# A two-layer graph kernel: second and third product regrouped into units of one PSUM bank by four tiles, layer norm one group ahead, loops unrolled

### What is the reference?

```
x_spec = adj^T @ x                                        # first product
y      = layernorm(x + adj @ (exp(-evals * t) * x_spec))  # second product
d      = rowsum(adj) ** -0.5   (0 where infinite)
h      = d[:, None] * (adj @ (d[:, None] * y))            # third product
out    = layernorm(y + h @ W.T + b)
```

### What does the change do?

- **Passes 1 and 2** are done in units of one bank by four tiles. A unit still is 1.05 MB, one ACT, one DVE instruction and 12 matmuls, but all 12 go to one bank, and the units of the last group of four tiles end bank after bank. `adj_t` is laid out by the host so that a unit is one contiguous block. Pass 0 keeps its units of one tile by four banks. The stationary parts are made four tiles at once.
- **Between passes** the copy, the transposes and the reading of a bank happen between the products of the next bank (`between`).
- **Layer norm** before pass 2: ACT writes normed rows times d for the next group of four tiles into `scaled` (`scale`), from which the stationary parts are made, and then normalises `nodes` (`normalise`). DVE makes var_eps, shift and the scales by d; POOL only the power of -0.5.
- **Nothing is retained**: each pass loads its 64 units. The reload of x is issued within the stream of loads, in two parts. x and the output are laid out by partition, x is loaded in 8 parts in pass 0. The first stationary part no longer stands behind the exponential, which goes behind unit 4.
- **Buffers**: raw 10 units (16 before), high 6 (4), low 5 (2), stat 2 groups of four tiles (4 tiles), evac 3 (2).
- All loops are written out.

```diff
-    RAW = 8
...
-    HIGHS = 4
-    LOWS = 2
+    RAWS = 10
+    HIGHS = 6
+    LOWS = 5
+    STATS = 2
+    EVACS = 3
...
+                if u == PASS + LAST:
+                    reload_x(0)
+                if u == PASS + LAST + RAWS:
+                    reload_x(1)
+                load(u)
...
+            def scale(g):
+                act.wait_ge(scales_ready, g + 1)
+                if g:
+                    act.wait_ge(stat_ready, 2 * GROUPS + g)
+                for m in range(GROUP):
+                    last = act.activation(scaled[:, m, :], nodes[:, g * GROUP + m, :], ACT.Identity,
+                                          bias=d_shift[:, g, m:m + 1], scale=d_rstd[:, g, m:m + 1])
+                last.then_inc(scaled_ready, 1)
+                act.wait_ge(scaled_ready, g + 1)
+                stat_high_part(2 * GROUPS + g)
...
+            for k in range(BANKS):
+                evacuate(BANKS + k)
+                if k == 3:
+                    scale(0)
+                if k == 5:
+                    normalise(0).then_inc(normed, 1)
+                split_high(PASS + LAST + HIGHS + k)
+            for u in range(2 * PASS + HIGHS, 2 * PASS + LAST + HIGHS):
+                split_high(u)
+                g = (u - 2 * PASS) // BANKS + 1
+                if g < GROUPS and u % BANKS == 6:
+                    scale(g)
+                if g < GROUPS and u % BANKS == 7:
+                    normalise(g).then_inc(normed, 1)
...
+            def bank_products(u, between=None):
...
+                for m in range(GROUP):
+                    cols = slice(m * BANK, (m + 1) * BANK)
+                    pe.matmul(psum[k][:, :], s_high[:, m, :], a_high[:, cols], start=False, stop=False)
+                if between:
+                    between()
+                pe.wait_ge(low_ready, u + 1)
...
-                pool.tensor_scalar(minus_mean[:, n, :], moments[:, n, :, 0], -1.0, None, ALU.mult)
-                pool.tensor_scalar(var_eps[:, n, :], moments[:, n, :, 1], EPS, None, ALU.add)
-                pool.drain()
-                pool.tensor_tensor(rstd[:, n, :], var_eps[:, n, :], minus_half[:, 0:GROUP], ALU.pow)
-                pool.drain()
-                pool.tensor_tensor(shift[:, n, :], minus_mean[:, n, :], rstd[:, n, :], ALU.mult)\
-                    .then_inc(rstd_ready, 1)
+            for c in range(NORMS):
+                pool.wait_ge(var_ready, c + 1)
+                pool.tensor_tensor(rstd[:, c, :], var_eps[:, c, :], minus_half[:, 0:GROUP], ALU.pow)\
+                    .then_inc(rstd_ready, 1)
...
+            for u in range(2 * PASS + LOWS, UNITS):
+                split_low(u)
+                h = (u - 2 * PASS) // BANKS
+                g = h + 1
+                if u % BANKS == 1 and 1 < g < GROUPS:
+                    row_stats(g)
+                if u % BANKS == (5 if g == 1 else 4) and g < GROUPS:
+                    scales(g)
+                if u % BANKS == 5:
+                    add_bias(h)
+                if u % BANKS == 7 and g < GROUPS:
+                    stat_low_part(2 * GROUPS + g)
...
+            for k in range(BANKS):
+                add_layer(k)
+                if k:
+                    scales(GROUPS + k - 1)
+                row_stats(GROUPS + k)
+            scales(NORMS - 1)
```

More of the change, by code:

```diff
@@ L153, in loop, with tiles_of, per_tile @@
[L153 to L161, removed]
+        def tiles_of(g):
+            return slice(g * GROUP, (g + 1) * GROUP)
+        def per_tile(row, g):
+            return row[:, tiles_of(g)].unsqueeze(2).broadcast_to([P, GROUP, C])
@@ L163, in _, with group_tiles @@
+        def group_tiles(ap):
+            return ap.rearrange("p (m c) -> p m c", m=GROUP)
         @block.sync
         def _(sp):
[L165 to L171, removed]
@@ L263, in normalise @@
-            def normalise(c, k, start=0, end=GROUP):
-                act.wait_ge(rstd_ready, c + 1)
-                for m in range(start, end):
-                    rows = nodes[:, k * GROUP + m, :]
-                    last = act.activation(rows, rows, ACT.Identity, bias=shift[:, c % NORMS, m:m + 1],
-                                          scale=rstd[:, c % NORMS, m:m + 1])
-                return last
-            act.wait_ge(x_loaded, 16)
-            peeled(0, GROUP, RAW, lambda i, m, j: split_tile(0, i, m, j))
@@ new lines, in _ @@
+            stat_high_part(0)
+            for u in range(PASS):
+                split_high(u)
+                if u == 4:
+                    act.wait_ge(decay_step, 2)
+                    act.activation(coefs[:, :], decay[:, :], ACT.Exp).then_inc(coefs_ready, 1)
+                if u % BANKS == 5 and u // BANKS + 1 < GROUPS:
+                    stat_high_part(u // BANKS + 1)
+            split_high(PASS)
+            split_high(PASS + 1)
+            split_high(PASS + 2)
+            evacuate(0)
@@ L323, in products, with last_row_bank @@
+            def last_row_bank(k):
+                h, q = divmod(k, HALF_BANKS)
+                u = PASS - HALVES + h
+                G, m = divmod(TILES - 1, GROUP)
+                s_high, s_low = stat_high[G % STATS][:, m, :], stat_low[G % STATS][:, m, :]
+                cols = slice(q * BANK, (q + 1) * BANK)
+                if q == 0:
                     pe.wait_ge(high_ready, u + 1)
-                    for k in banks:
-                        product(k, stat_low[m], high[high_slot], start=first)
@@ L326, in products @@
[L326 to L327 removed]
+                pe.matmul(psum[k][:, :], s_low, high[u % HIGHS][:, cols], start=False, stop=False)
+                pe.matmul(psum[k][:, :], s_high, high[u % HIGHS][:, cols], start=False, stop=False)
+                if q == 0:
                     pe.wait_ge(low_ready, u + 1)
[L329 to L331 removed]
```

587 lines of the change are left out of this document (292 added, 295 removed).

### Where does the old version spend its time?

How to read it: one execution, slowest core, us unless ns; L and a number is a source line. 1 busy time by engine, 2 the same in 40 slices (tenths; PEclk the granted TensorE clock), 3 DMA queues, 4 the chain that set the end, 5 groups by cost and what they waited for, 6 DMA issues and landing times.

```text
span 607.4 us, 7750 instructions
## 1 busy us (share of the span) xinstructions
PE 553.9 (91%) x2432; PEld 453.3 (75%) x2432; DVE 502.8 (83%) x482; ACT 431.3 (71%) x439; POOL 77.5 (13%) x72
## 2 busy tenths in 40 slices
PE   2999999999999999999999998888877789999990
PEld 1878888888888888888888886666665668888890
DVE  2788988889888989888898887767777769999996
ACT  4578888778776977777777757555556697777737
POOL 0000000000000003000000001555555400000035
PEclk9999999999999999999999999988889889999995
DMA  8999999999999999999997014977777779980004
GB/s 310 368 421 421 420 421 422 422 422 421 422 421 422 420 421 421 421 421 423 422 422 309 1 48 130 343 253 281 263 258 259 265 267 363 412 317 0 0 2 139
DMA packets 33429, 191.24 MB, mean 315 GB/s; under 512 B 3328, under 2 KB 9216, under 8 KB 10880
## 3 DMA queue, kind: packets, MB, share of 16 engines
q1 hardware_dynamic: 32832, 190.85, 79.4%
q10 hardware_dynamic: 576, 0.15, 0.1%
HBM read 188.89 MB, written 2.10 MB: 314 GB/s over the span
## 4 chain that ended last, share of the span: by engine, by line
issue 48%; PE 33%; POOL 7%; POOLq 6%; DMA 4%; DVE 1%; SPq 1%; ACT 0%; ACTq 0%; DVEq 0%
PE bank L311 32%; POOL var_eps L396 6%; DMA raw<-in_adj_dram 4%; POOLq L397 3%; POOLq L399 3%; POOL row_pow L405 1%; DVE low L425 1%; PE bank L341 1%; SPq L171 0%; POOL shift L400 0%; SPq L176 0%; ACT evac L254 0%; ACT nodes L268 0%; SPq L174 0%; ACTq L59 0%
## 5 line engine op out<-in xcount | busy, mean ns | idle before, releaser
L425 DVE TENSOR_TENSOR low<-raw,high 128x2048 fp32r<-128x2048 f32 x192 | 438.7, 2290 | 58.3 <-PE bank L311 38.6
L223 ACT ACTIVATE high<-raw 128x2048 fp32r<-128x2048 f32 x128 | 243.0, 1914 | 57.6 <-PE bank L311 57.5
L311 PE MATMUL bank<-high,stat_low 128*128 128x512 f32 x768 | 215.3, 399 | 34.6 <-ACT high L223 21.9
L311 PE MATMUL bank<-low,stat_high 128*128 128x512 f32 x768 | 212.3, 395 | 0.9 <-DVE low L425 0.7
L311 PE MATMUL bank<-high,stat_high 128*128 128x512 f32 x768 | 213.0, 396 | 0.0
L311 PEld LDWEIGHTS bank<-high,stat_low 128*128 128x128 f32 x768 | 146.2, 192 | 67.6 <-ACT high L223 20.9
L311 PEld LDWEIGHTS bank<-low,stat_high 128*128 128x128 f32 x768 | 146.1, 191 | 34.3 <-DVE low L425 3.9
L311 PEld LDWEIGHTS bank<-high,stat_high 128*128 128x128 f32 x768 | 147.4, 192 | 30.7
L220 ACT ACTIVATE high<-raw 128x2048 fp32r<-128x2048 f32 x64 | 122.9, 1920 | 37.4 <-DMA raw<-in_adj_dram 19.2
L268 ACT ACTIVATE nodes<-nodes,shift,rstd 128x128 f32<-128x128 f32 x61 | 24.8, 482 | 45.9 <-POOL shift L400 45.8
L395 POOL TENSOR_SCALAR minus_mean<-moments 128x4 f32<-128x4 f32 x16 | 17.4, 1085 | 285.5 <-DVE moments L464 285.5
(11 more groups left out here) (27 smaller groups left out, 66.8 us busy)
## 6 DMA issues: line engine op xcount, KB each, us to landing
raw<-in_adj_t_dram SPq DMA_DIRECT2D x112, 1024.0 KB, 11.6
raw<-in_adj_dram SPq DMA_DIRECT2D x64, 1024.0 KB, 26.8
out_dram<-nodes SPq DMA_DIRECT2D x8, 256.0 KB, 2.3
nodes<-in_x_dram SPq DMA_DIRECT2D x1, 512.0 KB, 5.2
nodes<-in_x_dram SPq DMA_DIRECT2D x1, 256.0 KB, 2.9
w_t_sb<-in_w_t_dram ACTq DMA_DIRECT2D x1, 64.0 KB, 10.0
bias_row<-in_b_dram ACTq DMA_DIRECT2D x1, 64.0 KB, 12.2
nodes<-in_x_dram SPq DMA_DIRECT2D x2, 0.5 KB, 16.7
```

Source lines behind the costliest of these rows:

```text
L223: act.activation(high[slot][:, :], piece, ACT.Copy).then_inc(high_ready, 1)
L311: return pe.matmul(psum[k][:, :], stationary[:, :], part[:, cols], start=start, stop=stop)
L425: dve.tensor_tensor(low[low_slot][:, :], raw[m][:, h * HALF:(h + 1) * HALF], high[high_slot][:, :].bitcast(fp32), ALU.subtract).then_inc(l ...
```

### What were the times without the change?

| | us |
|---|---|
| median of 3 runs | 608.65 |
| span of the profiled execution | 607.4 |
| PE busy | 553.9 (91%) |
| DVE busy | 502.8 (83%) |
| ACT busy | 431.3 (71%) |
| POOL busy | 77.5 (13%) |

### What happened to the run time?

Change in run time: -7.5%.

| | us | ratio to before, 95% interval |
|---|---|---|
| before, run beside it | 608.42 | |
| after | **562.86** (562.6 to 563.18) | 0.9248 [0.9225, 0.9271] |
| span of the profiled execution, after | 561.2 | |

The forecast was 565.6 us in 559 to 580: 2.7 us too high. First the slices of the page, which answer to the earlier trace rows.

A forecast was written before the change was run, and what follows sets the result against it. PE-bound, except that pass 2 lost 35.3 us, mostly to waits behind POOL's late norm chain. Span 607.4 - 35.3 - 1.8 - 1.4 - 1.3 - 3.2 = 564.4, plus 1.25: 565.6 us; range 559 to 580 (559 to 571 at 0.62).

The forecast's parts named there:

- Pass 2: Main term: with the norm a group ahead and mostly off POOL, pass 2 costs what pass 1 does, gaining 35.3 us.
- DVE's sum: Pass 2: DVE's work per group of eight units, put at 21.4 us against PE's 21.8, without the wait for POOL's power.
- the power begins only when DVE stops: Pass 2: POOL's power assumed to start only at the shift needing it, up to 1.3 us of idle DVE per group.
- the lag of 5.5 us: Pass 2: DVE, at 22.7 us per group, falls 0.9 us behind PE in each of six groups.
- a lead of 5: DVE's lead over PE entering pass 2, about 5 us, set against its lag, so PE loses about nothing (bounds 0 and 7).
- rival 1: DVE becomes the bound of pass 2, needing 23.9 us per group: 573, or 577 with the slower end; chance 0.23 (571 to 580).
- PE waits for the fifth evacuation some 0.9 us and for the seventh some 0.3: Between passes 1 and 2: late ACT costs PE 1.2 us, within a 10.6 us hand-over that gains 1.8 us.
- The start: Pass 0: first product at 10.7 us instead of 12.04, gain 1.4 us; loading x in eight pieces gains another 1.3.
- The end: From the last group's start T: DVE free at T + 12.7, eight banks at 2.8 us, end at T + 41.0, gain 3.2.
- DMA as the bound of passes 1 and 2: Rival 2: every unit loaded; at 363 GB/s a unit takes 2.89 us, giving 587 us; chance 0.04.
- the raw loop: Rival 3: loads wait for the low part ten units back, 31 us per ten units, giving 630 us; chance 0.03.
- the norm still being waited for: Rival 4, pass 2: ACT still waits in each group, half of the 35.3 us stays, 583 us; chance 0.05.

The follow-up runs named there:

- new_late: Changed kernel with a group's pass 2 statistics four units later (unit 5, not 1) and its scales two units later (6, not 4): 583.45 us, ratio 0.96.
- old_ahead: Kernel before, with the statistics of groups 2 to 7, and with them POOL's steps, two tiles earlier: 575.66 us, ratio 0.9476.
- new_pool: Changed kernel with the norm's small steps before pass 2 (minus_mean, var_eps, shift, two drains) back on POOL: 562.36 us, ratio 0.9254.
- new_load: Changed kernel with 16 more row statistics that nobody reads, on DVE in each of six groups of pass 2: 571.92 us, ratio 0.9412.
- new_raw7: Changed kernel with seven raw buffers instead of ten: 562.5 us, ratio 0.9255.
- old_both: Kernel before, with statistics two tiles earlier and var_eps and shift on DVE, POOL doing only the power: 584.06 us, ratio 0.9616.

### Why the prediction came out as it did

The spans can be cut at the same places in both traces (us):

| stretch | predicted gain | measured | from |
|---|---|---|---|
| start to pass 0's last tile | 1.4 + 1.3 | 3.2 | 184.85, 181.64 |
| pass 0 to 1 | 0 | 0.4 | 9.43 before; 196.09 - 181.64 less two units, 9.0 |
| pass 1 to 2, besides its products | 1.8 | 2.8 | 6.98 before; 371.78 - 343.08 less nine units, 4.2 |
| pass 2 | 35.3 | 35.4 | 204.1 before; 62 units at 2.720 |
| from the last group on | 3.2 | 4.4 | 44.2 before; 561.2 - 521.40 |
| sum | 43.0 | 46.2 | spans 607.4 and 561.2 |

**Pass 2** held in its result: the loss was the place of the norm's chain, and PE runs at 2.72 us per unit at the upper clock. new_late takes the place away and loses 20.6 us; old_ahead gives it to the old kernel and gains some 32.

**DVE's sum was the term mis-sized, and one of its parts was wrong.** Foreseen were 21.4 us per group and 1.3 of waiting for the power. Measured are 20.5 and 20.7 in the two groups in which DVE doesn't wait for a high part, with no wait for the power. The step "the power begins only when DVE stops" failed: the power started at 389.66, right behind var_eps, and ended at 392.65, in the middle of three low parts without a gap. So the lag of 5.5 us, which the prediction set against a lead of 5, did not exist, and rival 1, which made it larger, had nothing to stand on. The 0 that it took for DVE came out by luck: not because a lag and a lead cancel, but because DVE has time to spare. In new_pool DVE does wait 1.3 us in each group, as the prediction had assumed, and that costs nothing either, since the rest of its work is smaller than foreseen; new_load shows that DVE could take some 9.5 us more in pass 2 before the time grew. The rule of "GPSIMD Engine Reference" in the Trainium skill, section 1, holds in that the two contend (2.99 us here, 1.01 in the tail, where no low part runs). That POOL then waits until DVE stops, and the 1.3 us with it, was the prediction's own step, from the row of 4.60 us.

**Between pass 1 and 2** PE shows no wait for the reload of x, as predicted, but "PE waits for the fifth evacuation some 0.9 us and for the seventh some 0.3" was too much: the sets of transposes follow each other at 3.2 us, and only the one at 360.74 is late, by 0.3.

**The start**: 10.09 us for the first product, 10.7 predicted. The first unit landed at 7.94, as ACT's row shows, and not at the 8.6 that had been reckoned back from the fourth unit. No stall of PE is left in pass 0.

```profile
7.94 1.91 ACT L184 ACTIVATE high<-raw 128x2048 fp32r<-128x2048 f32 x1 [3.00 <-DMA raw<-in_adj_dram]
```

**The end**: T + 39.8 instead of T + 41.0, with DVE free at T + 12.5 (12.7 predicted) and 2.76 us per bank (2.8).

**Rivals.** DMA as the bound of passes 1 and 2 falls (PE never waits for a load there, ACT 1.1 us in all with ten raw buffers and 1.6 with seven), the raw loop falls with new_raw7, and the norm still being waited for is what new_late looks like.

**What stays open.** No run undoes one of these by itself: the units of one bank, the loops written out, the loading of all 64 units, the reload of x within the stream, the place of the exponential and the eight parts of x. Their share, some 11 us at the start, between the passes and at the end, is read from the cuts of two traces and not shown edit by edit.

### What carries over to other kernels?

A wait of 4 to 6 us behind a chain of tiny operations is cured first by starting the chain earlier; moving the operations to another engine gains less, and can lose where that engine is the bound later. Ask of buffers not only what the steady loop needs: here three low buffers were enough for it, and five paid at the hand-overs, where their number is how far an engine may run ahead. Speeding up one stage at an end of the kernel pays only up to the next engine in the chain (PE's banks for DVE, the loads for a warmed-up PE).

### What did the runs show of the hardware?

**POOL can get in between two instructions of DVE.** In new_pool three low parts run from 388.31 to 394.97; with 2.29 us for one alone and 4.49 for two, the first two end near 390.60 and 392.80 (worked out). POOL's two small steps, begun at 388.48 and 390.72 beside the first and second, end at 390.66 and 392.85, under 0.1 us after those, and the power, begun at 393.00, ends at 395.87, 0.9 after the third. Each waits for the end of the one low part that runs when it starts, then does its own work, and DVE's low parts stay as long as without it (6.66 us for three here; in the kernel after 6.70 for three beside a power, 6.69 for three from 511.94 on, where POOL rests).

It is not always one: the var_eps of the earlier trace rows begins at 386.33, 0.02 us before two low parts, and takes the length of both, and so it does group after group in the kernel before. Why it doesn't get in after the first of them isn't shown. The Trainium skill says the like in "SBUF — State Buffer", section "SBUF: two separate sides": the port pair that both share is held for a whole instruction, and the other blocks. The rows here agree for POOL, which waits. For DVE they differ, and the measurement decides: the power's last 0.9 us pass beside a low part of DVE without making it longer.

**Half pace at the start is cheap here.** The first product runs at 2.04 us for four matmuls, 1.17 with PE kept busy before it, and yet the time is the same within 0.3 us, as the loads of the first units are what PE waits for. It looks like the lower level of the clock, at which old_both's four matmuls took 2.06 us with a granted clock of 0.52; but the granted clock reads 1.00 over these first products, so the profile doesn't show it as such.
